# Attention heads: the plain scores of both halves of a unit in one pair of PSUM banks

### What is the reference?

```python
h = _L0_tok_ref(x, A, B)                       # A.T[x] @ B.T * 2
h = h + _L0_attn_ref(_layernorm(h), ...)
h = h + _L0_ffn_ref(_layernorm(h), ...)

# in _L0_attn_ref, b = 4 batches, n = 512 tokens, H = 8 heads, E = 16
scores = jnp.einsum('bhqd,bhkd->bhqk', q, k)
attn = jax.nn.softmax(scores, axis=-1) / jnp.asarray(HEAD_DIM ** 0.5, x.dtype)
out = jnp.einsum('bhsl,bhlv->bhsv', attn, v)
```

### What does the change do?

The second half's matmuls write banks 0 and 1 too, and both reductions read these. The wait for the banks is moved to match: before, the first half of unit u waited for the first reduction of unit u-1, and the second half for the second reduction of unit u-1. After, the first half waits for the second reduction of unit u-1, and the second half for the first reduction of unit u. Banks 2 and 3 are unused in this stage.

```diff
@@ -854,7 +854,7 @@
                         if a == 0 and u >= 2:
                             dve.wait_ge(nparts_made, 2 * (u - 1))
                         dve.wait_ge(score_ps, u * 2 + a + 1)
-                        dve.reduce_max(nmax[:, u % 2, 2 * a:2 * a + 2], bank(2 * a, 2), AX.X, negate=True)\
+                        dve.reduce_max(nmax[:, u % 2, 2 * a:2 * a + 2], bank(0, 2), AX.X, negate=True)\
                             .then_inc(max_made, 1)
 
             heads(head_slot)
@@ -1023,10 +1023,10 @@
                 def scores(a):
 
                     if live(u, 0):
-                        if u:
-                            pe.wait_ge(max_made, u * 2 + a - 1)
+                        if u or a:
+                            pe.wait_ge(max_made, u * 2 + a)
                         for t in (2 * a, 2 * a + 1):
-                            x = pe.matmul(bank(t), qT[0:KS, u, t * P:(t + 1) * P], kT[0:KS, u, :],
+                            x = pe.matmul(bank(t % 2), qT[0:KS, u, t * P:(t + 1) * P], kT[0:KS, u, :],
                                           start=True, stop=True)
                         x.then_inc(score_ps, 1)
 
```

### What does the profiler show before the change?

How to read it: one execution, slowest core, us unless ns; L and a number is a source line. 1 busy time by engine, 2 the same in 40 slices (tenths; PEclk the granted TensorE clock), 3 DMA queues, 4 the chain that set the end, 5 groups by cost and what they waited for, 6 DMA issues and landing times.

```text
span 1494.3 us, 21463 instructions
## 1 busy us (share of the span) xinstructions
PE 1399.0 (94%) x6784; PEld 639.8 (43%) x6784; DVE 998.3 (67%) x1559; ACT 1112.6 (74%) x1223; POOL 372.2 (25%) x501
## 2 busy tenths in 40 slices
PE   3478888799999999999999999999999999999997
PEld 1343324434444444444444444444444444444445
DVE  5778746626666666666666666666666666666666
ACT  0467867787777877777877778777787777877773
POOL 4311111212222122221222212222122221222218
PEclk7769999899999999999999999999999999999998
DMA  3000002401110111001111011110111101111326
GB/s 78 29 1 1 1 0 113 157 27 43 43 40 31 42 42 42 29 27 42 42 42 42 28 42 42 42 32 24 42 42 42 42 28 42 42 42 38 118 113 225
DMA packets 25648, 72.59 MB, mean 49 GB/s; under 512 B 5024, under 2 KB 6401, under 8 KB 25614
## 3 DMA queue, kind: packets, MB, share of 16 engines
q1 hardware_dynamic: 25102, 72.02, 14.1%
q0 software_dynamic: 512, 0.13, 0.1%
HBM read 55.08 MB, written 16.78 MB: 48 GB/s over the span
## 4 chain that ended last, share of the span: by engine, by line
PE 84%; ACT 5%; POOL 3%; DVE 3%; issue 3%; ACTq 0%; DMA 0%; POOLq 0%; DVEq 0%
PE banks L1167 26%; PE banks L1168 26%; PE banks L1154 25%; PE banks L1053 2%; PE banks L1040 2%; ACT sums L631 1%; PE banks L1029 1%; PE banks L1111 1%; POOL low L413 1%; ACT xT L577 1%; POOL wreg L521 1%; ACT hres L621 1%; POOL xT L521 1%; ACT hres L574 1%; PE banks L1065 1%
## 5 line engine op out<-in xcount | busy, mean ns | idle before, releaser
L915 DVE SCALAR_TENSOR_TENSOR hres<-banks,cur,hres 128x512 f32<-128x512 f32 x864 | 630.6, 748 | 320.8 <-PE banks L1154 319.9
L1167 PE MATMUL banks<-xT,wreg 128*128 128x512 f16 x1792 | 681.3, 380 | 3.6 <-DVE xT L869 1.4
L1168 PE MATMUL banks<-xT,wreg 128*128 128x512 f16 x1792 | 680.8, 380 | 0.0
L591 ACT ACTIVATE banks<-banks,cur 128x1024 f32<-128x1024 f32 x392 | 426.6, 1088 | 160.1 <-PE banks L1168 159.4
L1154 PE MATMUL banks<-zT,wreg 128*128 128x512 f16 x1792 | 533.9, 380 | 0.0
L594 ACT ACTIVATE banks<-banks,cur 128x1024 f32<-128x1024 f32 x392 | 426.6, 1088 | 80.0 <-PE banks L1168 79.6
L1167 PEld LDWEIGHTS banks<-xT,wreg 128*128 128x128 f16 x1792 | 175.2, 98 | 228.8 <-DVE sums L931 9.9
L1154 PEld LDWEIGHTS banks<-zT,wreg 128*128 128x128 f16 x1792 | 175.5, 98 | 206.3
L1168 PEld LDWEIGHTS banks<-xT,wreg 128*128 128x128 f16 x1792 | 175.7, 98 | 205.8 <-issue 1.5
L469 POOL CAST zT<-sums 128x512 f16<-128x512 f32 x112 | 68.5, 612 | 723.1 <-DVE sums L931 723.1
L471 POOL TENSOR_TENSOR zT<-sums,zT 128x512 f16<-128x512 f32 x112 | 129.6, 1158 | 9.0
(11 more groups left out here) (146 smaller groups left out, 674.0 us busy)
## 6 DMA issues: line engine op xcount, KB each, us to landing
qst<-gu_q SPq DMA_DIRECT2D x56, 512.0 KB, 3.3
qst<-dn_q SPq DMA_DIRECT2D x28, 512.0 KB, 4.4
hkeep<-hres SPq DMA_DIRECT2D x16, 512.0 KB, 2.6
xT<-hkeep SPq DMA_DIRECT2D x8, 512.0 KB, 7.0
out<-xT SPq DMA_DIRECT2D x16, 256.0 KB, 2.7
wreg<-hkeep SPq DMA_DIRECT2D x5, 512.0 KB, 7.9
out<-wreg SPq DMA_DIRECT2D x10, 256.0 KB, 2.0
wreg<-wqkv_T SPq DMA_DIRECT2D x1, 1536.0 KB, 7.2
```

Of the source, the lines that this page charges most:

```text
L591: act.activation(bank(0, 2), bank(0, 2), ACT.Copy, scale=cur[:, a, k:k + 1])\
L915: dve.scalar_tensor_tensor(out=av, in0=ps, scalar=sc, in1=av, op0=ALU.mult, op1=ALU.add)\
L1167: pe.matmul(bank(2 * m + h), w, xT[:, 2 * p + h, k, 0, :], start=(k == 0), stop=False, skip_group_check=k > 0)
L1168: pe.matmul(bank(2 * m + h), w, xT[:, 2 * p + h, k, 1, :], start=False, stop=True, skip_group_check=k > 0)\
```

### What were the times without the change?

| | us |
|---|---|
| median of 3 runs | 1496.09 |
| the profiled execution's own time | 1496.12 |
| span of its records | 1494.3 |
| busy: PE 94%, ACT 74%, DVE 67%, POOL 25% | 1399.0, 1112.6, 998.3, 372.2 |
| reduction of plain scores, 128x1024, x64 (L857, DVE) | 1.221 each |
| exponential, 128x512, x128 (L574, ACT) | 0.598 each |
| first and last start of a plain score matmul (L1029, PE) | 92.2 and 207.6 |
| reciprocal in the scale table, once (L826, DVE) | 2.941 |

### What was expected?

The prediction took ScalarE's loop (3.64 us per unit) as today's bound, replaced by a 4.20 us loop through the second reduction. Adding 14.5, 5 to 6 and perhaps half a microsecond gave about 20 us more: 1516 us, range 1509 to 1524.

### Did it help?

The kernel now needs 1.5% more time.

| | before | after |
|---|---|---|
| median | 1496.24 us (1494.19 to 1496.49, 4 runs) | 1517.23 us (1516.6 to 1519.38, 4 runs) |
| ratio to before | | 1.0146, 95% interval 1.0128 to 1.0163 |
| span of the profiled run | 1494.3 us | 1515.7 us |

What follows compares the result with a forecast made beforehand.

Steps and rivals of the forecast that it cites:

- The main cause: In the heads stage, a unit's first plain scores need both reductions of the unit before, closing a new loop of 4.20 us.
- The period: One unit of the heads stage, reduction to reduction, was to take 4.20 us, 0.56 more than 3.64.
- the term of the 26 units: Slots 6 to 31, which carry the values product, were to lose 0.56 us each, 14.5 us together.
- The six first units: Six slots before the values product: two times pair, reduction and handovers, 4.4 us per slot against 3.4, 5 to 6 us more.
- The other wait: Second half's scores wait for the first reduction, which was to end just in time, 0.27 us before the second pair.
- The reciprocal: The 2.9 us reciprocal on VectorE was to cost perhaps half a microsecond more than before.
- Nothing behind the stage takes it back: Stages following the heads wait for that stage, so they were to recover none of its loss of about 20 us.
- The rival: TensorE's 0.42 us idle merely moves and ScalarE's loop still sets the period: 1496 to 1498 us; within 0.2% given 0.03.

### Why was the prediction right?

The forecast was 1516 us (1509 to 1524), and 1517.23 was measured. Point by point:

**The main cause.** In a unit with the values product, the first half's scores now wait until the second reduction of the unit before has ended. That closes a loop: the second reduction (1.23 us), its handover to TensorE (0.05), then 2.20 us of TensorE's own list (first half's scores, transposed score, values product, row of maxima, transposed score) up to the second half's scores, and 0.63 from there to the next second reduction. The terms add up to 4.11 us and the unit takes 4.12; ScalarE's loop, which ruled before, takes 3.64. 26 units times 0.48 us are 12.5 us of the 21. The runs show this: with that one wait tightened in the kernel before and four banks still in use, the kernel took 1514.1 us (1496.77 without it) and the period was 4.12 us, and with both waits tightened, still without shared banks, it took 1516.58 us, as the change does. With the second reduction cut from 1.22 to 0.69 us in the changed kernel the period was 3.64 us again and the loss fell from a ratio of 1.0146 to 1.0037; with the first reduction cut by as much the period stayed at 4.11.

The waits keep reading and writing of a bank apart: after the change every pair starts after the reduction of its banks has ended, in the steady units 0.05 us after it for the first half and 0.27 for the second. The Trainium skill ("PSUM — Partial Sum Buffer", section "Summary: rules for kernel authors") says that what is read from PSUM while a matmul runs should lie in a different bank from the one the matmul writes, or at least in a different quadrant. No run here let the two overlap in one bank, so none tests it.

**The period, slightly mis-sized.** The prediction had 4.20 us (reduction 1.23, reaction 0.14, 2.19 to the second pair, 0.64 to its reduction), because it took TensorE's reaction to the end of a reduction for as long as that to the end of an exponential, 0.14 us. From the end of the reduction to the pair it measured 0.05 us (170.62 to 170.67). So the term of the 26 units was 12.5 us instead of 14.5. The whole stretch from the first values product to the last reduction grew by 13.4 us. Within a tenth that is 25 periods at 0.48 us more (12.0), 1.1 for the first of them, whose values product still ran at half clock (5.26 us instead of 4.12), and 0.4 around the reciprocal.

**The six first units, under-sized.** The prediction took a unit there as twice pair, reduction and handover, all at the slow clock, 4.4 us instead of 3.4, and so 5 to 6 us more for the six. The trace has 8.3 (21.1 to 29.5), and a unit took 4.78 us (101.33 to 106.11). The term that was short is the pair. It was taken at 0.85 us, the share that the chain of waits gave it, but from the start of a slow pair to the reduction it is 1.08 us (100.25 to 101.33).

Both kernels ran at half clock from behind their first scores through the fourth unit, and by its end the kernel after had already lost 4.9 us (18.5 us for four units against 13.6). So at least 4.9 of the 8.3 us are waiting alone. In the other 3.4 us waiting and clock are mixed, because the kernel before came to full speed at 107.9 us and the kernel after only at about 125.

**Why the clock stayed low is open.** TensorE's clock was granted at 0.57 from 92 to 113 us and 0.77 from 113 to 140, where it had been 0.66 and then 1.00 from 112 us. It went with the first half's wait: with that wait alone tightened, TensorE was at half speed for 32 us from the first score, with the second half's alone for 13, and before the change for 16. The Trainium skill ("TensorE: Matmul & The Clock Gate", section "What's actually happening") says that the throttled state is the default and that activity releases it. The traces agree only in part. TensorE was busy 14.1 of 21 us in those first units, against 17.2 of 20 before, and came to full speed later. But with the second reduction cut, its records left no gap from 100 to 116 us, and the clock was 0.50 throughout.

**The other wait costs nothing in the steady units.** The second half's scores now wait for the first reduction of their own unit. The prediction saw that the first reduction ends 0.27 us before the second pair needs it. That held: in the changed kernel 167.26 + 1.22 = 168.48, and the pair starts at 168.75. With this wait alone tightened the period stayed at 3.64 us. It still cost something, 1501.78 us against 1496.77. Of the 3.2 us that the stage was longer in its trace, 2.4 lie around the one reciprocal of 2.94 us, behind which the second half's scores waited 2.16 us and TensorE fell to half speed for some microseconds.

**The reciprocal.** Half a microsecond more had been forecast; it delays the stage by 1.8 us after the change and by 1.4 before, so 0.4.

**"Nothing behind the stage takes it back."** Nearly so: the stretch behind the last reduction was 1.6 us shorter, because its first output projections ran at full clock after the change (1.02 us for two matmuls) and at half clock before (1.92). On the other side the stage began 1.4 us later. That is not the change's doing: the first plain score starts between 89.5 and 93.6 us over the eight traces, and the instructions ahead of it are the same in all.

**The rival did not come true.** The prediction's rival said that TensorE's 0.42 us of idle before the transposed score would merely move, and the time stay at 1496 us. That idle is tied to ScalarE's exponential and is still 0.42 us; the new wait of 0.31 us stands behind it.

**How much of the closeness is luck.** The mechanism is the one that was forecast, but that the total came within 1.3 us is luck. The prediction had 15.0 us for the steady units with the reciprocal, and they measured 13.4; it had 5 to 6 for the first units, and they measured 8.3. The later start (+1.4) and the shorter stretch behind (-1.6) cancel too.

### What carries over to other kernels?

Whether two engines need a double buffer between them is not judged by whether the consumer has slack on average: VectorE's two reductions filled only 2.45 us of 3.64. Add up the loop that a shared buffer closes, with all that the producer's in-order list holds between two fills, and compare it with the period of the loop that rules today; here 1.23 + 0.05 + 2.20 + 0.63 = 4.11 against 3.64. Here only one of the two new waits was in that loop, and the order of the work in TensorE's list told which; the other was free until something long, a reciprocal, stood ahead of the work it waited for. Moving work out of one part of such a loop can put it into another: with the values product moved ahead of the first half's scores the period was 4.14 us instead of 4.12, and the kernel took 1525.35 us.

### What did the runs show of the hardware?

- TensorE's clock moved with the waits, but not with their length alone. In the first units it stayed at half speed for some 16 us longer after the change (32 us from the first score instead of 16). With the second half's wait alone, one wait of 2.16 us was followed by a granted clock of 0.62 from 150 to 154 us. In the kernel after the change a wait of 1.57 us behind the reciprocal left it at 1.00 (158 to 166 us).
- From the end of a reduction on VectorE to the start of the matmuls that waited for it passed 0.05 us; from the end of an exponential on ScalarE to the matmul that waited for it about 0.15. From the start of a pair of matmuls to the reduction that waited for it passed 0.64 us at full clock and 1.08 at half.
- Writing matmul output into the pair of banks that has just been read cost nothing that these runs can tell from a pair read one reduction earlier: ratios of 1.0146 (1.0128 to 1.0163) with shared banks and 1.0137 (1.0120 to 1.0154) with the same waits and four banks.
- A maximum over 2 x 512 columns in PSUM on 128 partitions took 1.22 us and one over 2 x 256 columns 0.69, so halving the columns took 43% off.
